# Attention scores as plain float32 products over 64 rows, and the fill wait at the first scatter

## The diff under test

The scores become one float32 product per head over the 64 partitions on which the head lies, 128 columns each: set g has four pairs, the head of a pair on the lower half of the partitions writing to the first bank of the set and the other to the second. The rounded parts of queries and keys, the block-diagonal keys, GpSimd's work on them, its per-batch copy of the keys for the context, and VectorE's low part of the queries are gone; context g=0 now waits only for ScalarE's copy of the queries. The probabilities of a set are ordered by half, then by pair. GpSimd's wait for the fill moves from ahead of its first step to the first scatter.

```diff
-        qT_parts = [rounded("qT_high", "qT", [P, HC, P]), rounded("qT_low", "t2", [P, HC, P])]
-        kv_pair_parts = [rounded("kv_pair_high", "w_kr", [P, 2, 2 * P]), rounded("kv_pair_low", "w_kr", [P, 2, 2 * P], 4 * P * 4)]
-        kvT_parts = [rounded("kvT_high", "w_q1", [P, N]), rounded("kvT_low", "kvT_all", [P, N])]
...
-            def keys_turned(b):
-
-
-                q = b % 2
-                wait(pool, sc_done, 2 * (b - 1))
-                for pair, keysT in zip(kv_pair_parts, kvT_parts):
-                    pool.tensor_tensor(pair[:, q, :].rearrange("p (r n) -> p r n", r=2),
-                                       keysT[:, b * P:(b + 1) * P].bitcast(F32).unsqueeze(1).broadcast_to([P, 2, P]),
-                                       const["block"].unsqueeze(2).broadcast_to([P, 2, P]), ALU.mult).then_inc(keysT_ready, 1)
-
-            def keys(b):
-                q = b % 2
-                wait(pool, cx_done, b - 1)
-                pool.tensor_copy(kv_now[:, q, :], kv[:, :, :].rearrange("p b d -> p (b d)")[:, b * DC:(b + 1) * DC]).then_inc(keys_ready, 1)
-
-            for g in range(B // 4):
-                pool.wait_ge(kt_ready, g + 1)
-                part = slice(g * SG, (g + 1) * SG)
-                pool.tensor_copy(kvT_parts[0][:, part], kvT_all[:, part]).then_inc(keys_step, 1)
-                pool.wait_ge(keys_step, 2 * g + 1)
-                pool.tensor_tensor(kvT_parts[1][:, part], kvT_all[:, part], kvT_parts[0][:, part].bitcast(F32), ALU.subtract).then_inc(keys_step, 1)
-                if g == 0:
-                    pool.wait_ge(keys_step, 2)
-                    keys_turned(0)
-            pool.wait_ge(keys_step, B // 2)
-            keys(0)
...
             def scatter(b, choices=range(TOPK)):
+                if b == 0:
+                    pool.wait_ge(init_done, 64)
...
-                if there(c + 1) and c > 0:
-                    keys(c + 1)
-                if there(c + 2):
-                    keys_turned(c + 2)
...
-            pool.wait_ge(init_done, 64)
             for c in range(B):
...
-                act.copy(qT_parts[0][:, :, :], A[:, :].rearrange("p (a n) -> p a n", a=HC)).then_inc(qT_ready, 1)
+                act.copy(qT[:, :, :], A[:, :].rearrange("p (a n) -> p a n", a=HC)).then_inc(qT_ready, 1)
...
+            def head(a, r):
+
+                return slice((r * HH // 2 + a) * P, (r * HH // 2 + a + 1) * P)
+
             def scores(b, g):
-                q = b % 2
                 if g == 0:
-                    pe.wait_ge(qTlow_ready, b + 1)
-                    pe.wait_ge(keysT_ready, 2 * b + 2)
+                    pe.wait_ge(qT_ready, b + 1)
+                    pe.wait_ge(kt_ready, b // 4 + 1)
 
                 wait(pe, pT_ready, 2 * (b - 1) + g + 1)
-                for n in range(HH // 2):
-                    for k, x in PARTS:
-
-                        mm = pe.matmul(SC[g][:, 2 * n * P:2 * (n + 1) * P], qT_parts[x][:, g * HH // 2 + n, :], kv_pair_parts[k][:, q, :],
-                                       start=((k, x) == PARTS[0]), stop=((k, x) == PARTS[-1]))
+                for a in range(HH // 2):
+                    for r in range(2):
+                        rows = slice(r * DC, (r + 1) * DC)
+                        mm = pe.matmul(SC[g][:, head(a, r)], qT[rows, g * HH // 2 + a, :], kvT_all[rows, b * P:(b + 1) * P], start=True, stop=True)
                 mm.then_inc(sc_done, 1)
...
             def context(b, g):
-                q = b % 2
                 pe.wait_ge(pT_ready, 2 * b + g + 1)
                 if g == 0:
-                    pe.wait_ge(keys_ready, b + 1)
+                    pe.wait_ge(rope_step, 4)
                     if there(b + 1):
-                        pe.wait_ge(qTlow_ready, b + 2)
+                        pe.wait_ge(qT_ready, b + 2)
                     else:
                         pe.wait_ge(cTlow_ready, b)
-                by_parity = probsT[:, g, :].rearrange("p (a r n) -> p r a n", r=2, n=P)
+                by_parity = probsT[:, g, :].rearrange("p (r a n) -> p r a n", r=2, n=P)
                 for r in range(2):
-                    mm = pe.matmul(A[r * DC:(r + 1) * DC, g * 512:(g + 1) * 512], kv_now[:, q, :], by_parity[:, r, :, :], start=True, stop=True)
+                    mm = pe.matmul(A[r * DC:(r + 1) * DC, g * 512:(g + 1) * 512], kv[:, b, :], by_parity[:, r, :, :], start=True, stop=True)
...
-            def query_low(b):
-
-                dve.wait_ge(qT_ready, b + 1)
-                dve.tensor_tensor(qT_parts[1][:, :, :], A[:, :].rearrange("p (a n) -> p a n", a=HC), qT_parts[0][:, :, :].bitcast(F32),
-                                  ALU.subtract).then_inc(qTlow_ready, 1)
...
-                if there(c + 1):
-                    query_low(c + 1)
```

More of the change, by code:

```diff
@@ L64 @@
 TG = SG // P
-CONSTS = {"ident": P, "tri": P, "same_turn": P, "ones": P, "cos": DC, "sin": DC, "iota": E, "home": TOPK, "spare": TILES, "block": 2}
+CONSTS = {"ident": P, "tri": P, "same_turn": P, "ones": P, "cos": DC, "sin": DC, "iota": E, "home": TOPK, "spare": TILES}
 def const_columns():
@@ L145, in program @@
         cT = sb("cT", [P, HC, P])
-        kv_now = sb("kv_now", [P, 2, DC])
         negmax = sb("negmax", [P, 2, H])
@@ L247, in program @@
         tr_done, tr_ready, kt_done, kt_ready = (sem(n) for n in ("tr_done", "tr_ready", "kt_done", "kt_ready"))
-        qp_done, qT_ready, qTlow_ready = sem("qp_done"), sem("qT_ready"), sem("qTlow_ready")
-        keys_step, keysT_ready, keys_ready = sem("keys_step"), sem("keysT_ready"), sem("keys_ready")
+        qp_done, qT_ready = sem("qp_done"), sem("qT_ready")
         sc_done, nm_ready, pr_ready = sem("sc_done"), sem("nm_ready"), sem("pr_ready")
@@ L465, in step @@
                     rows_low(c - 2)
-                if there(c + 1) and c > 0:
-                    keys(c + 1)
-                if there(c + 2):
-                    keys_turned(c + 2)
                 if there(c - 4):
                     scatter(c - 4)
-            keys_turned(1)
-            keys(1)
             pool.wait_ge(ld["sh"], 48)
@@ L1144, in step @@
                     output_weights()
-            query_low(0)
             maxima(0, 0)
@@ L1268, in constants @@
         "spare": N + P * np.arange(TILES) + r[:, None],
-        "block": r[:, None] // DC == np.arange(2),
     }.items():
```

## What the kernel has to compute

```python
kv_rope = kv_c * cos[None] + _rotate_half(kv_c) * sin[None]
q_r = jnp.einsum('bshq,hqr->bhsr', q_big, W_qr)
k_r = jnp.einsum('bld,hdr->bhlr', kv_rope, W_kr)
scores = jnp.einsum('bhsr,bhlr->bhsl', q_r, k_r)
attn = jax.nn.softmax(scores, axis=-1)
ctx_c = jnp.einsum('bhsl,bld->bhsd', attn, kv_rope)
...
topk_w, topk_idx = jax.lax.top_k(scores, TOP_K)
...
eo = jnp.einsum('ecf,edf->ecd', jax.nn.silu(g) * u, w_down)
```

## Baseline

| what | us |
|---|---|
| time, median of three runs (752.59 to 752.78) | 752.77 |
| the profiled execution's own time | 747.99 |
| its span | 746.2 |
| TensorE busy (89% of the span) | 663.9 |
| VectorE busy | 450.6 |
| ScalarE busy | 338.5 |
| GpSimd busy | 389.6 |
| DMA that fills the slots, on the chain of waits | 64.02 to 112.85 |
| first twelve score products behind it, on that chain | 2.56 |

### Profiler output for the unedited kernel

How to read it: one execution, slowest core, us unless ns; L and a number is a source line. 1 busy time by engine, 2 the same in 40 slices (tenths; PEclk the granted TensorE clock), 3 DMA queues, 4 the chain that set the end, 5 groups by cost and what they waited for, 6 DMA issues and landing times.

```text
span 746.2 us, 12536 instructions
## 1 busy us (share of the span) xinstructions
PE 663.9 (89%) x4028; PEld 560.4 (75%) x4028; DVE 450.6 (60%) x1156; ACT 338.5 (45%) x1021; POOL 389.6 (52%) x371
## 2 busy tenths in 40 slices
PE   3997807999999999989989999999999999999930
PEld 1576607888878888867878888888888888888830
DVE  0834704898899899987545555445455545545406
ACT  1145405677667776754214344334444434434320
POOL 3653003245766576667403565656666666565650
PEclk9998968999999999999999999999999999999975
DMA  9999996001111111222455999999999999999759
GB/s 266 420 356 355 353 368 230 1 33 61 46 62 69 54 46 61 77 71 97 137 180 148 238 251 250 238 221 254 225 256 266 267 248 247 244 210 261 167 68 326
DMA packets 89784, 144.19 MB, mean 193 GB/s; under 512 B 8080, under 2 KB 63728, under 8 KB 89328
## 3 DMA queue, kind: packets, MB, share of 16 engines
q1 hardware_dynamic: 62352, 108.58, 44.9%
q0 software_dynamic: 23472, 30.65, 22.0%
q10 hardware_dynamic: 3888, 4.04, 1.6%
HBM read 78.58 MB, written 64.65 MB: 192 GB/s over the span
## 4 chain that ended last, share of the span: by engine, by line
PE 71%; SPq 9%; DMA 8%; DVE 5%; issue 3%; ACT 3%; POOL 2%; POOLq 0%; ACTq 0%
PE SC L926 24%; PE A L947 8%; PE A L946 8%; DMA xbuf<-empty 7%; PE A L732 6%; SPq L332 6%; PE SC L746 6%; PE bank L779 5%; PE bank L847 4%; PE A L767 4%; PE SC L869 3%; PE A L884 2%; DVE qT_low L1021 2%; ACT qT_high L555 2%; POOL xbuf L456 1%
## 5 line engine op out<-in xcount | busy, mean ns | idle before, releaser
L501 POOL DMA_INDIRECT y<-yo_all,home x131 | 202.7, 1547 | 156.5 <-ACT yo_all L636 75.6
L926 PE MATMUL SC<-xnT_all,w_o 128*128 128x256 f32 (+3 forms) x876 | 190.2, 369 | 0.0
L926 PEld LDWEIGHTS SC<-xnT_all,w_o 128*128 128x128 f32 (+1 forms) x876 | 150.9, 187 | 19.7 <-issue 0.3
L636 ACT ACTIVATE yo_all<-A,chosen 128x256 f32<-128x256 f32 x192 | 76.9, 471 | 88.3 <-PE A L947 88.3
L456 POOL DMA_INDIRECT xbuf<-xrow,slot_row x96 | 96.0, 1000 | 27.4 <-issue 26.8
L1237 DVE TENSOR_TENSOR kvT_all<-xnT_all,SC 128x384 f32<-128x384 f32 x64 | 35.5, 554 | 120.7 <-PE SC L926 120.7
L565 ACT ACTIVATE probs<-SC,negmax 128x128 f32<-128x128 f32 x256 | 89.7, 398 | 10.6 <-DVE negmax L1034 10.5
L1175 DVE COPY xnT_all<-bank 128x384 f32<-128x384 f32 x128 | 65.4, 553 | 30.7 <-PE bank L847 30.7
L946 PE MATMUL A<-w_o,kvT_all 128*128 128x256 f32 x274 | 81.6, 379 | 1.4 <-ACT yo_all L636 1.4
L947 PE MATMUL A<-t,qT 128*128 128x256 f32 x274 | 81.6, 379 | 0.0
L646 ACT ACTIVATE xnT_all<-SC 48x384 f32<-48x384 f32 x64 | 30.9, 483 | 79.9 <-PE SC L926 79.9
(11 more groups left out here) (159 smaller groups left out, 1150.5 us busy)
## 6 DMA issues: line engine op xcount, KB each, us to landing
w_o<-ew SPq DMA_DIRECT2D x64, 496.0 KB, 4.0
xbuf<-empty SPq DMA_DIRECT2D x4, 6576.0 KB, 49.0
fused<-xbuf SPq DMA_DIRECT2D x64, 411.0 KB, 5.9
y<-zrow SPq DMA_DIRECT2D x2, 2432.0 KB, 29.6
t<-ew SPq DMA_DIRECT2D x64, 48.0 KB, 4.7
y<-yo_all,home POOLq DMA_INDIRECT x131, 6.0
x_all<-x SPq DMA_DIRECT2D x4, 512.0 KB, 13.6
w_q<-wq SPq DMA_DIRECT2D x2, 1024.0 KB, 16.9
```

The source lines that it names most:

```text
L501: pool.indirect_dma_start(y2[e % 2], bass.IndirectOffsetOnAxis(ap=home[:, e % NS, j:j + 1], axis=0), yo[e % 4][:, j, :], None, compute_op= ...
L636: ins = act.activation(yo[e % 4][:, j, :], yps(j), ACT.Copy, scale=chosen[:, e % NS, 0, j:j + 1])
L926: mm = pe.matmul(ps[:, lo:hi], w[:, d, a:b], XT[e % 2][:, d, lo:hi], start=(d == 0), stop=(d == DCH - 1))
```

## On the chip

Faster: a run takes 5.5% less time than it did.

The changed kernel took 710.91 us (709.77 to 711.08, four runs); the kernel before took 752.68 us (751.12 to 752.78) beside it. The ratio is 0.9446, with a 95% interval of 0.943 to 0.9463: 41.8 us less, where 46 were forecast. The time lies in the forecast range.

The account below looks back on a forecast made before the run. TensorE was taken to bound the kernel in the attention steps. Savings of 20.6 (stop), 1.5 (slow clock), 22 (steps) and 2 (first scores) sum to 46 us, giving 707 us, range 697 to 718.

Parts of the forecast that it names:

- The main cause: Ahead of the first normalised rows: moving the fill wait to the first scatter removes TensorE's 20.6 us idle.
- The slow clock behind the stop: Behind the idle gap: the 1.2 GHz stretch, twelve score products in 2.56 us instead of 1.42, goes; some 1.5 us.
- The step's gain: Attention steps: eight score products take at most 0.9 us per set; 1.5 us less per step, 22 over 15 steps.
- The part on VectorE: Attention steps: VectorE loses 1.24 us per step, ending the short wait before the context; about 12.3 of 13.3 us remain.
- the second set: Second score set of a step: can't save all, as the projection behind needs ScalarE's context copy, about 1.02 us.
- The fear: Attention steps: VectorE's and ScalarE's fixed order holds the step near 14 us, giving 717 us; likelier than the slower kernel.
- What comes ahead of the stop: Ahead of the first scores: GpSimd's preparation of keys goes, giving perhaps 2 us.
- The strongest opposite case: Scores and scatters: 64-row products show whole latency, 16 x 0.275 us per step, fill wait returns; about 774 us; slower 0.02.

## Afterwards

### Why the prediction was nearly right in the sum and wrong in a step

**The main cause holds.** The change gained 41.8 us (752.7 to 710.9), and the largest single part is the stop that moving the fill wait removed. In the trace before, TensorE stood idle for 20.6 us, from 95.05 to 115.64, because the root for the first normalised rows sat on GpSimd behind its wait for the fill. With the wait alone moved to the first scatter a chip that took 745.5 us took 724.9, a gain of 20.6 us, and GpSimd never waited for the fill again. That the two figures are the same is chance: the gain also holds some 1.7 us of slow clock, and in the traces taken on that chip the fill ended earlier than in the trace before, near 111 us instead of 112.85.

**The slow clock behind the stop** was put at 1.5 us. Along the traces the changed kernel gains 1.8 us from the first turned rows to the next scores g=1; the pieces that were slower there at a granted 1.2 GHz were 0.69, 2.56 and 0.70 us against 0.37, 1.42 and 0.44, 1.7 us in all. With the wait put back into the changed kernel the clock fell to 0.58 in the idle stretch again.

**The step's gain was mis-sized.** The prediction took "full-array float32 products of 128 columns" at 3.58/32 = 0.112 us, expected at most 0.9 us for eight of them, and 1.5 us less per step, 22 us in all. The 32 records belong to 16 products: the source loops over eight groups and two halves of the depth. A plain float32 product stands as two records in these traces, while a product in the rounded type stands as one. Eight products are sixteen records, 1.79 us one after another. They took 1.09, because neighbours in the queue overlap when they lie on different halves of the array and in different banks; with neighbours kept on the same half and in the same bank they took 1.64, and the kernel 725.9 us. Which of the two makes the overlap, the halves or the banks, no run separates. In place of 1.5 us the step lost 0.7 (14.78 to 14.09), and the traces show about 9 us from it behind the stop. Plain float32 by itself would have been a loss: over full rows against block-diagonal keys, four products in eight records, a set took 1.73 us and the step 15.07. By these sets a product of 256 columns costs 0.43 us in plain float32 and 0.12 in the rounded type (1.73/4 and 1.42/12), 3.7 times as much. The Trainium skill, "FP8 and Floating Point Precision", TensorE Precision Notes, gives true float32 four passes through the array, and the 3.7 times of this trace come near it.

**Two costs were not foreseen.** The gate behind a set of 64-row products took 0.64 us instead of 0.44, and the projection 3.09 instead of 2.82. With full-row float32 products both went back (0.45 and 2.83).

**The part on VectorE and the second set.** That the readout of the queries would leave the chain was right. Putting VectorE's 1.24 us pass back as unread work brought 0.33 us per step back. The fear that VectorE's or ScalarE's fixed order would hold the step near 14 us found the number for the wrong reason: the step is 14.09 us with TensorE busy in 39.94 of 40. The second set was to be held up by ScalarE's copy of the context, put at 1.02 us from a row that is the copy of the queries. The copy of the context does take 1.01 us, but it holds the projection back by no more than 0.1.

**What comes ahead of the stop** was put at 2 us, as GpSimd's preparation of keys ahead of the first scores. The size was near and the source wrong. In the kernel before, TensorE's first scores began at 58.55 us, after 2.36 us of waiting for VectorE's low part of the queries; in the changed kernel they began at 57.35. With VectorE's pass put back as unread work they began at 58.44 us, against 57.24 of the changed kernel on the same chip. So the whole 1.2 us are VectorE's, and GpSimd's preparation was worth nothing there. The place of the stop is reached at 93.6 us with the old scores and at 89.2 with the new, both without a wait there: 4.4 us. About 1.3 of them are a stretch at half the clock in the first of the two traces, where the 24 score products from 58.60 us on took 4.38 us instead of 2.93 and the turns of the probabilities behind them began 1.3 us later (67.27 against 65.98). So the new scores save some 3.1 us ahead of the stop.

**The two parts of the change do not simply add.** What is saved ahead of the stop is worth nothing while the wait for the fill stands. With the new scores alone the gain was 10.6 us, with the move alone 20.6, together 31.2; adding the 4.4 gives 35.6, which is 745.5 less the 709.8 us of the changed kernel on another chip. That it fits so closely is partly luck: the 4.4 hold 1.3 us of clock, and some 1.1 us are counted in both gains, as GpSimd's two key products (0.62 and 0.57 us) stood between the end of the fill and the root and leave the chain by either edit.

**The sum came near by luck.** Along the traces the gain is 5.8 us ahead of the stop, 20.6 at it, 1.8 behind it and 9 in the steps, some 37 in all. The step's term was some 13 us too large, and three things that nobody forecast gave most of it back. The saving ahead of the stop was 3.1 us instead of 2. The trace before has a stretch at half the clock around 69 to 75 us that cost it about 2.6 us. And the timed runs differ by 4.6 us more than the two traces. The half-clock stretches of this stage are not understood: the changed kernel has none in two traces and none in a third with the wait put back, while the trace before, the one with the move alone and those of three variants of the scores and of VectorE's pass each have one somewhere from 58 to 75 us.

**The last 4.6 us stay open, with a likely cause.** The kernel before took 752.7, 745.5 and 751.6 us in three sets of runs, and the changed kernel 710.9 and 709.8 in two. On the chip on which the kernel before took 745.5 us, four traces show the last piece of the fill issued at 63.2 to 64.0 us and a median landing of 47.2 to 48.8 us. On the one on which it took 751.6, two traces show 66.9 and 67.7 us, and 51.2 and 52.8; the trace of the changed kernel has 66.3 and 53.0, that of the kernel before 64.0 and 49.0. Added up, an estimate from these figures, the fill ends near 111 to 112 us on the one chip and 118 to 121 on the other, and only a kernel that waits for it would get longer by that. The spread of the runs decides nothing: 4.6 us with the wait kept and the new scores, 0.9 with the wait moved and the old scores, but 3.0 with both changed on the other chip. No trace of a 752 us execution was taken, so that its stop was longer than 20.6 us is argued and not shown.

**The strongest opposite case**, each product showing its whole 0.275 us and the wait coming back at the scatters, found nothing: a record in a set costs 0.068 us, and no wait came back. The fill had ended near 119 us, and the first scatter began at 130.

### What to carry to other kernels

A wait in an in-order queue should stand at the first instruction that needs it: here the fill was needed four steps later than it was waited for, and the move was worth 20.6 us without touching any arithmetic. It also decides what other gains are worth, since whatever is saved ahead of such a stop is only waited away. Before a product is priced from a trace, count the products in the source and set them against the records. And two heads over 64 rows each pay when neighbours in the queue lie on different halves and banks, here 1.09 us for a set against 1.64; without that overlap plain float32 was slower than the twelve products in the rounded type (1.64 and 1.73 us against 1.42).

### What the runs showed that was not expected

- Leaving the 64-row form costs the next full-row product about 0.2 us (gate 0.64 against 0.44; projection 3.03 against 2.82 where nothing else delayed it). Going from the context, whose products use half of the columns, into full-row scores cost 0.19 us before, and into 64-row scores nothing.
- The overlap is partial: 1.09 us for a set that takes 1.64 with its products half by half, a factor of 1.5.
- The fill kept all 16 DMA engines busy beside the attention steps, and TensorE did not suffer from it: the two steps from 92.36 us on took 14.0 and 14.1 us, as the later ones did. A piece of the fill landed in 53.0 us in this trace and in 49.0 in the trace before, but in 47.2 in the half-by-half kernel on another chip, so the difference is no sign that the steps slowed the fill.
- The same fill took a different time from chip to chip, 47.2 to 48.8 us per piece on one and 51.2 to 52.8 on another, and the kernel that waited for it differed by 6.1 us (745.5 and 751.6).
